# Attention and a sorted mixture of experts on one core: one table read ahead of the first row load, and eight pairs of the second pass loaded in two halves

## The diff under test

SP's table reader loses its parameter for a part of the 24 places. In the first trip of the first pass all 24 places are read by one load, and the loads of the 24 tiles follow without a pause. In the second pass eight pairs (0 to 7) and no longer four are loaded in two halves. `s_part` has eight semaphores for that in place of four, and the eight `s_fold` become two that are used in turn, and POOL waits for group g-2 ahead of the DMA of group g.

```diff
-SPLIT_PAIRS = 4
+SPLIT_PAIRS = 8
...
-    def read(k, i, count=V):
+    def read(k, i):
...
-        low = V - count if count > V // 2 else 0
-        cut = min(max(P - i * V - low, 0), count) if isinstance(i, int) else count
-        for half, part in enumerate((slice(low, low + cut), slice(low + cut, low + count))):
+        cut = min(P - i * V, V) if isinstance(i, int) else V
+        for half, part in enumerate((slice(0, cut), slice(cut, V))):
             row = (column * 2 + k) * 2 + half
             if part.stop > part.start:
                 eng.load(regs[part], table[row:row + 1, bass.ds(i * V - half * P + part.start, part.stop - part.start)])
-        return [nc.snap(r, min_val=0, max_val=max_val) for r in regs[low:low + count]]
+        return [nc.snap(r, min_val=0, max_val=max_val) for r in regs]
...
-        s_fold = [sem(f"weights_with_bias_ready{g}") for g in range(GROUPS)]
+        s_fold = [sem(f"weights_with_bias_ready{n}") for n in range(2)]
...
             def load_first(k, i):
-                firsts = first_rows(k, i, V // 4 if first_trip(i) else V)
+                firsts = first_rows(k, i)
                 for j in range(PAIRS):
                     if not first_trip(i):
                         sp.wait_ge(s_put[j], put_count(k, i, j))
-                    elif 2 * j == V // 4:
-                        firsts += first_rows(k, i, V - V // 4)
...
+                if g >= 2:
+                    pool.wait_ge(s_fold[g % 2], 16 * (g // 2))
                 pool.dma_start(we[:, :, group(g)],
...
-                               accum_op=ALU.add).then_inc(s_fold[g], 16)
+                               accum_op=ALU.add).then_inc(s_fold[g % 2], 16)
...
-                        act.wait_ge(s_fold[g], 16)
+                        act.wait_ge(s_fold[g % 2], 16 * (g // 2 + 1))
```

## The program it belongs to

```python
q, k, v = heads(dec @ Wq.T + bq), heads(enc @ Wk.T + bk), heads(enc @ Wv.T + bv)   # 16 heads of 16
att = einsum('bqhd,bhde->bqhe', q, einsum('bthd,bthe->bhde', k, v)) * scale        # no softmax
x = x + layer_norm(att + dec, ln_gamma, ln_beta)        # dec = layer_norm(x), enc = context

tokens = layer_norm(x)
top2_w, top2_idx = top_k(softmax(tokens @ gate_w.T), 2)            # 2 of 16 experts
y = relu(einsum('nh,edh->ned', tokens, expert_w) + expert_b)
x = x + sum of the two chosen y, each times its weight
```

## Baseline

| | value |
|---|---|
| time of the profiled execution | 861.95 us |
| span, first to last instruction | 860.2 us |
| median of the three runs | 861.96 us |
| PE / DVE / ACT / POOL busy | 88% / 78% / 69% / 69% of the span |
| PE clock granted, mean | 0.95 |
| DMA | 218.42 MB, mean 254 GB/s |

### One profiled run, no edit

The page is one execution under the profiler, slowest core; times in us unless marked ns, Lnnn a source line. Parts: engine busy times, 40 slices in busy tenths (PEclk is TensorE's granted clock), DMA queues, the critical chain, the costliest instruction groups (busy, mean ns, idle before and its releaser), DMA issues. The chain is left out here.

```text
span 860.2 us, 20808 instructions
## 1 busy us (share of the span) xinstructions
PE 755.0 (88%) x5501; PEld 665.2 (77%) x5502; DVE 668.3 (78%) x2218; ACT 590.9 (69%) x1683; POOL 593.1 (69%) x783
## 2 busy tenths in 40 slices
PE   8999999999999999999997988889793899988800
PEld 5887888888888888888864988778772899987800
DVE  5999999999999999999985887687651577655510
ACT  5988899998999999899962665455441566655500
POOL 5585677677776767666662677777773577777774
PEclk9999999999999999999999999899896999999965
DMA  7799988999988777766415899999976999999421
GB/s 200 148 258 307 261 254 249 255 265 252 253 268 246 230 233 239 242 221 204 150 58 155 298 307 327 323 307 313 314 259 218 386 403 405 390 325 306 157 104 67
DMA packets 141740, 218.42 MB, mean 254 GB/s; under 512 B 38975, under 2 KB 72255, under 8 KB 141655
## 3 DMA queue, kind: packets, MB, share of 16 engines
q1 hardware_dynamic: 111847, 131.21, 46.9%
q0 software_dynamic: 29808, 86.20, 33.0%
HBM read 96.36 MB, written 116.80 MB: 248 GB/s over the span
## 5 line engine op out<-in xcount | busy, mean ns | idle before, releaser
L667 POOL DMA_INDIRECT bins<-row_in,put_at x143 | 138.6, 969 | 60.0 <-issue 44.2
L667 POOL DMA_INDIRECT out_rows<-y,put_at x143 | 138.5, 969 | 59.4 <-issue 38.4
L639 POOL DMA_INDIRECT bins<-rows x128 | 130.0, 1016 | 70.6 <-POOL rows L632 47.9
L746 PE MATMUL ps_q<-h_t,wq 128*128 128x256 f32 x512 | 131.6, 379 | 1.3 <-ACT h_t L974 1.3
L746 PEld LDWEIGHTS ps_q<-h_t,wq 128*128 128x128 f32 x512 | 91.7, 189 | 14.7 <-ACT h_t L974 1.7
L1033 ACT ACTIVATE ps_q<-ps_q,row_in 128x256 f32<-128x256 f32 x144 | 58.6, 444 | 52.7 <-PE ps_q L860 52.7
L1077 DVE BATCH_NORM_STATS2 st<-y 128x6 f32<-128x512 f32 x128 | 89.6, 700 | 5.4 <-DMA y<-in_x 3.3
L858 PE MATMUL ps_q<-we_head,row_head 128*128 x288 | 88.2, 306 | 5.4 <-DVE row_rest L1325 5.4
L541 POOL TENSOR_TENSOR c_rest<-c_sb,c_head 128x240 fp32r<-128x240 f32 x64 | 47.6, 744 | 62.6 <-DVE y L1187 58.4
L616 POOL TENSOR_TENSOR y<-y,beta_sb 128x512 f32<-128x512 f32 x64 | 85.1, 1329 | 0.8 <-DVE y L1187 0.8
L859 PE MATMUL ps_q<-we_head,row_rest 128*128 x288 | 82.2, 285 | 0.0
(11 more groups left out here) (173 smaller groups left out, 2390.7 us busy)
## 6 DMA issues: line engine op xcount, KB each, us to landing
bins<-zeros SPq DMA_DIRECT2D x48, 768.0 KB, 4.6
row_in<-bins SPq DMA_DIRECT2D x136, 260.0 KB
row_in<-bins SPq DMA_DIRECT2D x152, 132.0 KB, 2.1
y<-in_x SPq DMA_DIRECT2D x64, 256.0 KB, 4.8
c_sb<-in_ctx_t SPq DMA_DIRECT2D x64, 120.0 KB, 4.7
we<-in_we_t SPq DMA_DIRECT2D x8, 512.0 KB, 5.7
we<-be_dram POOLq DMA_DIRECT2D x8, 512.0 KB, 7.8
we<-row_in POOLq DMA_DIRECT2D x8, 512.0 KB, 6.2
```

Of the source, the lines that this page charges most:

```text
L639: pool.indirect_dma_start(out=bins[0], in_=r[:, t, :], out_offset=bass.IndirectOffsetOnAxis(ap=r[:, t, POS_COL:POS_COL + 1].bitcast(I32), ...
L667: pool.indirect_dma_start(out=bins[1] if k == 0 else out, in_=row_in[:, t, :] if k == 0 else y[:, t, :], out_offset=bass.IndirectOffsetOnA ...
L746: mm = pe.matmul(ps_q[dc][:, 0:S], wq[:, c, dc * P:(dc + 1) * P], h_t[:, c, :, :], start=(c == 0), stop=(c == KC - 1))
```

## Forecast, written ahead of the run

POOL's puts were taken to set the pace of both passes, so starts count. 861.95 - 3.7 (first pass) - 2.5 (second pass) = 855.75, stated as 855.8 us, range 853.9 to 860.2.

## On the chip

The edit saved 0.64% of the run time.

The changed kernel takes 855.99 us (median of 7 runs, 854.82 to 859.0) against 861.9 us before (7 runs, 860.87 to 864.87). The ratio is 0.9936, 95% interval 0.9914 to 0.9959: faster by 5.9 us. The prediction was 855.8 us. The profiled execution took 854.82 us, 7.1 us less than the profiled one of before. It is the shortest of the seven, so its rows show the change at its best.

The account below looks back on a forecast made before the run.

Parts of the forecast that it names:

- What bounds the passes: Both passes: POOL's puts set the pace, so a microsecond won where their unbroken row begins goes through to the end.
- The read of 24 places: SP's table read at the first pass's front: 1.82 us, upper end 4.9; first tile's load 1.3 us later.
- The first pass: Start of the first pass: one read ahead gets pair 2 put at 473.1 in place of 476.78, 3.7 us won.
- Not counting the clock: First pass's front: PE idles 1.4 us; a clock fall would leave 2.3 of the 3.7 us, but was left out.
- The second pass, pair 4: Second pass's start: pair 4's half lands at 666.3, PE's gap falls to 0.7 us, 3.95 us won at first.
- The second pass, pair 8: Second pass, first whole pair: lands at 678, PE waits some 2 us, the pass's win falls to 2.5 us.
- Semaphores at nothing: POOL's six extra waits, each for a DMA issued some 43 us earlier, were costed at nothing.
- A read paid by the place: Rival, first pass: 24 places take 4.9 us, only 0.6 us is won; 858.9 us, chance 0.14.
- Halves that cost back most: Rival, second pass: pair 8 later or PE's clock falls, 0 to 1.1 us won; say 857.8 us, chance 0.18.
- Both wins whole: Rival, both passes: pair 8 lands on SP's issue times, 3.7 and 3.95 us won; 854.3 us, chance 0.12.
- The reckoning by bytes moved: Second pass: if only bytes moved counted, halves would lose 1.9 us and win nothing; 860.2 us.
- The choke of the DMA engines: Rival, second pass: halves cost double beside puts, pair 6 is put 8.1 us later; 866.4 us, chance 0.04.

Follow-up runs that it names:

- e6: Changed kernel with all twelve pairs of the second pass's first trip in halves, not eight: 855.89 us, ratio 0.9924.
- e10: Changed kernel, but the table is read as 8 places ahead of the first load and 16 behind the first eight loads: 856.27 us, ratio 0.993.
- e4: Changed kernel, but the 24 places are read by two reads, 6 then 18, both ahead of the first load: 862.11 us (one run).
- e8: Changed kernel, but from pair 3 on partial sums stand two pairs behind x1 in SP's load order, not one: 858.25 us, ratio 0.9931.
- e5: Changed kernel with six pairs in halves, not eight: 857.28 us, ratio 0.9944.
- e2: Changed kernel, but the table is read in two parts, 6 and 18 places, as before; eight pairs in halves stay: 860.9 us, ratio 0.9981.
- e3: Kernel before with only the eight weight-bias semaphores made two, with POOL's six extra waits: 862.43 us, ratio 1.0003.
- e11: Changed kernel, but all places are read ahead in two reads, 18 from place 0, then 6 from place 18: 856.26 us (one run).

## Afterwards

### Why the prediction was right

**What bounds the passes.** Right. In the second pass POOL's puts are unbroken from pair 6 on in all fourteen profiles, but for 0.44 us ahead of pair 10 in e6 and 0.40 ahead of pair 7 in e10. In the first they are from pair 3 on at the latest. The win at the starts came through to the end.

**The read of 24 places.** Taken as 1.82 us, measured 1.63, and the first load goes out 1.1 us later against 1.3 (458.85 - 456.39 is 2.46 from the end of SP's waits, 457.98 - 456.64 is 1.34 before). The number was near by luck, as the reason for it was false: that no load is in flight isn't what makes it cheap, since the read of 18 takes 3.68 us then too (e4). PE's read, by which it was priced, starts at place 0 like the new one, and the old read of 18 at place 6. Had the kernel read 24 places from place 6, my argument would have given the same 1.82 us and been wrong by about 3 us, an estimate from 0.204 us a place.

**The first pass.** 3.7 us foretold, 22.7 - 18.9 = 3.9 in the profile, 3.65 of medians for this edit alone. Pair 4's load was issued at 464.28 and took 3.52 us; foretold were 464.5 and 3.38. Pair 2 is put at 472.66. The prediction had PE's side ready at 472.7 and POOL at 473.1, so that POOL's pace decided. In fact POOL put pair 1 0.7 us earlier than that, could have put pair 2 at 472.42, and waited 0.24 us for PE's side: right to 0.4 us, with the order of the last two changed. Not counting the clock was right for the likelier case; it fell in e8's execution and held in the five other profiles with this front.

**The second pass, pair 4.** A wait of 0.7 us was foretold, none came: the half landed by 662.12, 13.6 us behind the last put, where 666.3 - 652.6 = 13.7 was foretold, and PE was that much later by a slower start. Pair 2 is put 3.8 us earlier, foretold 3.95. Pair 5's wait of 0.89 us was not foretold: the sum had its transposes right behind pair 4's. In other profiles pair 4 did wait, up to 1.99 us in e5.

**The second pass, pair 8.** This was the least certain size. The price of a half by the DMA share and POOL's 27% gave a landing at 678, 25.4 us behind the first pass's last put. Eight profiles with whole tiles from pair 8 on have PE starting there after 24.4 to 25.8 us. So the size came out, but not surely the mechanism. SP issues the second of these tiles, its 34th load, here in the changed kernel:

```profile
668.26 0.44 SPq L490
```

That is 19.7 us behind the last put, and with the 4.59 us of such a tile it would land after 24.3; PE starts after 24.7. In the eight profiles the issue comes after 19.5 to 20.1 us, and PE starts 0.1 to 1.1 us later than issue and 4.59 us give. SP's issue times alone thus come as near as the sum of engine time, and no run tells the two apart. The prediction had them at 23.9, since it took 0.475 us for each issue, and some took longer. Its two figures for pair 9, 2.1 and 1.9 us behind pair 8, don't agree with one another, but nothing hangs on it: PE found pair 9 landed and took it up 1.92 us later (675.13), less than POOL's 2.55.

The win, foretold 2.5 us and 1.1 if the clock falls, was 3.1 in the changed kernel's profile (32.3 - 29.2), 1.2 in e2's and e8's where PE's transposes took 1.12 us at the lower clock. So both cases occur, and what the win is worth in an execution hangs on the clock. The runs of e2, where this edit stands alone, put it at 1.4 us of medians (0.6 to 2.7), so that 2.5 lies near the upper end.

**The rest.** Semaphores at nothing: right (e3). The sum, 6.2 us, is 5.9 by the medians (3.5 to 7.4 by the interval of the ratio) and 7.1 by the two profiles. Such closeness is in part chance: two profiled executions with the same instructions at a start differ by over 2 us there (A of 18.9 and 21.1, B of 18.3 and 20.8).

**The rivals.** A read paid by the place: out by the 1.63 us. Halves that cost back most: its condition, a clock that falls ahead of pair 8, was met in the profiles of e2, e4 and e8 and for a part in e10, so it had more to it than 0.18 says, but the time of the changed kernel is not in its range. Both wins whole: no, the wait ahead of pair 8 was there. The reckoning by bytes moved, 1.9 us lost in the second pass: out, as e2 is 0.6 to 2.7 us faster than before. The choke of the DMA engines: out, most clearly by e6, where all twelve pairs are in halves and C is as short as in any.

### What to carry to other kernels

Where one engine's unbroken row of instructions sets a pass, look at the instruction at which its last long wait ends, and follow that back through the fixed order of the other engines: here a table read of 3.7 us and a load twice too large stood in front of the fifth tile, not of the first, and giving up 1.1 us at the first tile won 3.9 at the fifth. Loading first the half that is wanted first pays although it costs more DMA time in all, as long as the bill is read where it falls due, at the first load behind the split ones. Price a part by a row that agrees with it in form, start and size as well as in its surroundings; with four rows of reads at hand, I chose by the loads in flight and had not looked at the start.

### What the runs showed of the hardware that was not expected

- A read of table places into SP's registers took 3.68 us for 18 places from place 6, behind six loads and with none in flight, and 1.61 us for 18 from place 0. Six from place 18 took 1.28 us, 16 from place 8 took 0.98, eight from place 0 took 0.72, 24 from place 0 took 1.63. Later in the pass 24 from place 24 took 1.43 to 3.35 us. The Trainium skill, "Runtime: NRT & Kernel Launch", Instruction fetch mechanics, states about 200 ns a register, for loads from HBM; that agrees with the starts at 6 and 18 (0.204 and 0.213) and not with those at 0 and 8 (0.06 to 0.16).
- Behind 2.38 us of idleness of PE ahead of pair 8 the granted clock was 0.54 in one execution (e2) and 1.00 in another (changed), at the same place of the program. At the front it fell to 0.50 behind gaps of 1.34 and 0.77 us (e8) and held behind gaps of 2.73 and 0.32 us (e11).
- The same instructions, issued within 0.3 us of the same time behind the last put, brought the same load to PE 1.3 us apart in different executions of the second pass's start (13.5 to 14.8 us behind the last put), which is as much as most edits there are worth.
